# An attention block with adapters: V weighed in 64x32 tiles, natural order of heads, the projection's weight turned on VectorE, layer norm weights loaded by rows

## What was changed

In pass V, `v_bd` (blocks of two heads with zeros between them, 128x64) becomes `v_heads` (64x32 blocks, no zeros): 128 matmuls of 64 rows by 32 columns for a tile instead of 64 of 128 by 64. The probabilities have four buffers instead of two; groups 2 and 3 are turned in a row and then all heads are weighed. The result is in natural order, so the projection's weight is loaded like the other weights, and DVE turns it (in `prep`) instead of PE. The layer norm's weights are loaded as rows of 32 elements and turned once by DVE.

```diff
@@ load_columns
-                with nc.allow_non_contiguous_dma(reason="layer norm weights by square"):
-                    for a in range(NB):
-                        sp.dma_start(ln_cols[a * SQ:(a + 1) * SQ, n, :],
-                                     (q_w, q_b, k_w, k_b)[n].rearrange("(m j) -> j m", j=SQ)).then_inc(cols_in, 16)
+                for a in range(NB):
+                    sp.dma_start(ln_raw[a * SQ:(a + 1) * SQ, n, :],
+                                 (q_w, q_b, k_w, k_b)[n].rearrange("(m j) -> m j", j=SQ)).then_inc(cols_in, 16)
@@ load_w
-                elif p == O:
-                    for g in range(4):
-                        src = w_out.rearrange("n (c g d) -> n g c d", g=4, d=DH)[bass.ds(b * P, P), g, :, :]
-                        sp.dma_start(w_raw[:, g * KC * DH:(g + 1) * KC * DH].rearrange("p (c d) -> p c d", d=DH), src).then_inc(w_loaded, 16)
@@ tensor: prep, tail
             def prep(p, b):
-                if p == V or isinstance(b, int) and b == KC:
+                if isinstance(b, int) and b == KC:
                     turn_w(p + 1, b)
 
             def tail(p, t, i, u):
                 if p == V:
+                    turn_probs(t, 2)
+                    turn_probs(t, 3)
                     pe.wait_ge(v_spread, t + 1)
-
                     pe.wait_ge(tr_ready[1 - u], uses(V, i + u) + 1)
 
-                    def weigh_v(g):
-                        pe.wait_ge(pT_ready[g % 2], 2 * t + g // 2 + 2)
+                    def weigh_v(half):
+                        for w in range(2):
+                            pe.wait_ge(pT_ready[w], 2 * t + half + 2)
+                        pe.sem_inc(weigh_begun, 1)
                         for s in range(2):
                             for n in range(4):
-                                hp = 4 * g + n
-                                col = hp // 2 % 4 * P + s * S
-                                last = nc.tensor.matmul(xps[2 + hp // 8][S * (hp % 2):S * (hp % 2) + S, col:col + S],
-                                                        v_bd[:, s, hp, :], pT_sb[:, g % 2, n, s * S:(s + 1) * S], start=True, stop=True)
-                        last.then_inc(pT_used[g % 2] if g < 3 else turned[u], 1)
-
-                    for g in range(4):
-                        if g > 0 and g < 3:
-                            turn_probs(t, g + 1)
-                        weigh_v(g)
+                                for g, two in ((2 * half, 0), (2 * half + 1, 1), (2 * half + 1, 0), (2 * half, 1)):
+                                    rows = slice(two * S, (two + 1) * S)
+                                    last = nc.tensor.matmul(xps[2 + two][DH * g:DH * g + DH, n * P + s * S:n * P + s * S + S],
+                                                            v_heads[rows, s, 4 * g + n, :], pT_sb[rows, g, n, s * S:(s + 1) * S], start=True, stop=True)
+                        return last
+
+                    weigh_v(0)
+                    weigh_v(1).then_inc(turned[u], 1)
@@ scalar: copy_probs, tail
-                if g >= 2:
-                    act.wait_ge(pT_used[g % 2], (2 * t if g % 2 == 0 else t) + 2)
-                elif g == 0:
-                    act.wait_ge(pT_used[0], 2 * t + 1)
-                elif not (isinstance(t, int) and t == 0):
+                if g == 0 and not (isinstance(t, int) and t == 0):
                     act.wait_ge(turned[1 - u], uses(V, i + u) + 1)
-                nc.scalar.activation(pT_sb[:, g % 2, :, :].rearrange("p a n -> p (a n)"), xps[g % 2][:, :], ACT.Copy).then_inc(pT_ready[g % 2], 1)
+                nc.scalar.activation(pT_sb[:, g, :, :].rearrange("p a n -> p (a n)"), xps[g % 2][:, :], ACT.Copy).then_inc(pT_ready[g % 2], 1)
...
-                    last = nc.scalar.activation(tr_sb[:, 1, 4 * h:4 * h + 4, :].rearrange("p k n -> p (k n)"), xps[2 + h][:, :], ACT.Copy)
+                    last = nc.scalar.activation(tr_sb[:, 1, :, :].rearrange("p (k two) n -> p two k n", two=2)[:, h, :, :],
+                                                xps[2 + h][:, :].rearrange("p (k n) -> p k n", k=HC), ACT.Copy)
@@ vector: step, prep
+                if i == 4 * NT:
+                    dve.wait_ge(cols_in, 64 * NB)
+                    nc.vector.transpose(ln_cols[:, :, :].rearrange("p n m -> p (n m)"), ln_raw[:, :, :].rearrange("p n j -> p (n j)")).then_inc(cols_turned, 1)
...
             def prep(p, b):
-                if p == O and not (isinstance(b, int) and b == KC):
+                if p >= V and not (isinstance(b, int) and b == KC):
                     turn_w(p + 1, b)
                 split_w(p + 1, b)
@@ gpsimd: build_alibi
-                    nc.gpsimd.memset(v_bd[:, :, :, :], 0.0).then_inc(alibi_step, 1)
-
```

More of the change, by code:

```diff
@@ L63, in adaln_attention_ffn @@
     COLUMN_TILES = {t: n for n, t in enumerate(t for t in range(GT) if t not in ADAPTER_TILES)}
-    assert R2 <= KC * P // 32 and HEADS <= KC * P // 32 and S * 2 == P and FCH * 3 == D + AG and 4 * R2 == P and 2 * MAXR == P and NG == 4
+    assert KC * NB == SQ and R2 <= KC * P // 32 and HEADS <= KC * P // 32 and S * 2 == P and FCH * 3 == D + AG and 4 * R2 == P and 2 * MAXR == P and NG == 4
     assert OB == 2 and E * OB == NT and KC == 2 * HC
@@ L123, in adaln_attention_ffn @@
         x_in = sb("x_in", [P, 3, HC, P], F32, cond)
-        over_act = sb("over_act", [P, 5 * D - 3 * HC * P], F32, cond)
+        over_act = sb("over_act", [P, 5 * D - 3 * HC * P - 4 * KC * NB], F32, cond)
+        ln_raw = sb("ln_raw", [P, 4, KC * NB], F32, cond)
         x_tr = sb("x_tr", [P, 3, HC, P], F32, cond)
@@ L167, in adaln_attention_ffn @@
         attn = ExitStack()
-        v_bd = sb("v_bd", [P, 2, HEADS // 2, 2 * DH], F32, attn)
-        pT_sb = sb("pT_sb", [P, 2, 4, P], F32, attn)
+        v_heads = sb("v_heads", [P, 2, HEADS // 2, DH], F32, attn)
+        pT_sb = sb("pT_sb", [P, 4, 4, P], F32, attn)
         attn.close()
@@ L198, in adaln_attention_ffn @@
         ids_packed = sem("ids_packed")
-        ids_in, ident_ready, cols_in, cols_scaled, consts_ready = (
-            sem(n) for n in ("ids_in", "ident_ready", "cols_in", "cols_scaled", "consts_ready"))
+        ids_in, ident_ready, cols_in, cols_turned, cols_scaled, consts_ready = (
+            sem(n) for n in ("ids_in", "ident_ready", "cols_in", "cols_turned", "cols_scaled", "consts_ready"))
         x_loaded, xT_stored, xT_loaded = ([sem(f"{n}{r}") for r in range(3)] for n in ("x_loaded", "xT_stored", "xT_loaded"))
@@ L218, in adaln_attention_ffn @@
                              "exp_ready", "sum_ready", "rsum_ready", "probs_ready", "pT_done"))
-        pT_ready, pT_used = sem2("pT_ready"), sem2("pT_used")
-        alibi_step, v_spread = sem("alibi_step"), sem("v_spread")
+        pT_ready = sem2("pT_ready")
+        alibi_step, v_spread, weigh_begun = sem("alibi_step"), sem("v_spread"), sem("weigh_begun")
         res_loaded, out_stored = (sem2(n) for n in ("res_loaded", "out_stored"))
@@ L233, in adaln_attention_ffn @@
             sem(n) for n in ("ag_done", "ag_ready", "gate_step", "gate_exp", "a_ready", "aT_done", "aT_ready"))
-        from_one_pe = [*turned, *c_turned, *pT_used]
+        from_one_pe = [*turned, *c_turned]
         from_one_act = [*cT_ready, *tr_ready, *pT_ready]
@@ L1116, in mid @@
                 if isinstance(t, int) and t == 0:
-                    act.wait_ge(alibi_step, HEADS + 5)
+                    act.wait_ge(alibi_step, HEADS + 4)
                 else:
@@ L1123, in mid @@
                 for s in range(2):
-                    pairs = v_bd[:, s, :, :].rearrange("p (g m) d -> p g m d", g=4)
+                    pairs = v_heads[:, s, :, :].rearrange("p (g m) d -> p g m d", g=4)
                     for two in range(2):
-                        last = nc.scalar.activation(pairs[two * S:(two + 1) * S, :, :, two * DH:(two + 1) * DH],
+                        last = nc.scalar.activation(pairs[two * S:(two + 1) * S, :, :, :],
                                                     heads[s * S:(s + 1) * S, :, :, two, :], ACT.Copy)
@@ L1212, in _ @@
             over_steps(step, nothing)
-            dve.wait_ge(cols_in, 64 * NB)
+            dve.wait_ge(cols_turned, 1)
             nc.vector.tensor_scalar(ln_cols[:, 0:2, :], ln_cols[:, 0:2, :], SCALE, None, ALU.mult).then_inc(cols_scaled, 1)
@@ L1254, in softmax @@
                 if isinstance(t, int) and t == 0:
-                    dve.wait_ge(alibi_step, HEADS + 5)
+                    dve.wait_ge(alibi_step, HEADS + 4)
                     for w in range(2):
@@ L1492, in build_alibi @@
                 if part == 0:
-                    nc.gpsimd.memset(v_bd[:, :, :, :], 0.0).then_inc(alibi_step, 1)
                     for s in range(2):
-                        pool.wait_ge(alibi_step, s + 1)
+                        if s:
+                            pool.wait_ge(alibi_step, s)
                         nc.gpsimd.iota(rel[s * S:(s + 1) * S, :], pattern=[[1, S]], base=0, channel_multiplier=-1,
```

(8 more changed lines are left out.)

## What the kernel has to compute

```python
c    = einsum('bsi,boi->bso', x, weight[adapter_ids])          # expert weight of each sequence
q,k,v = split(clip(c @ w_qkv.T, -8, 8))
q, k = layer_norm(q, q_w, q_b), layer_norm(k, k_w, k_b)        # 32 heads of 32 features
scores = where(causal, q @ k.T * scale + alibi, -inf)          # per head, 64x64
attn   = softmax(scores) @ v
x = x + attn @ w_out.T
x = x + x @ (w_ffn @ w_base).T ...                             # base layer, LoRA, FFN with ranks by gate
```

## Where the time went without the edit

| | |
|---|---|
| time, median of 3 runs | 1622.51 us (1622.36 to 1628.0) |
| the profiled execution's own time / its span | 1621.11 us / 1619.3 us |
| PE busy, share of the span | 1576.5 us (97%) |
| DVE, ACT, POOL busy | 1043.6 (64%), 570.0 (35%), 386.0 us (24%) |
| chain that ended last, by engine | PE 88%, DVE 3%, DMA 3%, SP's queue 2%, issue 2% |

### One profiled run, no edit

How to read it: one execution, slowest core, us unless ns; L and a number is a source line. 1 busy time by engine, 2 the same in 40 slices (tenths; PEclk the granted TensorE clock), 3 DMA queues, 4 the chain that set the end, 5 groups by cost and what they waited for, 6 DMA issues and landing times.

```text
span 1619.3 us, 33907 instructions
## 1 busy us (share of the span) xinstructions
PE 1576.5 (97%) x11562; PEld 1394.4 (86%) x11562; DVE 1043.6 (64%) x1810; ACT 570.0 (35%) x1005; POOL 386.0 (24%) x266
## 2 busy tenths in 40 slices
PE   7999799999999999999999999999999999999998
PEld 6999799998777778777888888878888999999998
DVE  6878688885988988898777778653333332333333
ACT  5766577764111111111555555531111112111110
POOL 0020212213221542121333343321222222111110
PEclk9999899999999999999999999999999999999999
DMA  8886776764344344444766655456555555455542
GB/s 288 256 294 222 170 235 221 236 211 137 98 124 130 91 123 111 130 104 120 153 127 126 125 117 118 106 160 178 168 168 138 116 150 97 99 127 127 115 118 82
DMA packets 495106, 243.50 MB, mean 150 GB/s; under 512 B 415260, under 2 KB 431644, under 8 KB 494500
## 3 DMA queue, kind: packets, MB, share of 16 engines
q1 hardware_dynamic: 495012, 242.22, 56.8%
HBM read 178.95 MB, written 63.20 MB: 150 GB/s over the span
## 4 chain that ended last, share of the span: by engine, by line
PE 88%; DVE 3%; DMA 3%; SPq 2%; issue 2%; ACT 1%; POOL 0%; DVEq 0%; ACTq 0%
PE acc L825 56%; PE acc L701 13%; PE wps L825 7%; PE xps L810 2%; PE xps L918 2%; PE xps L799 2%; PE xps L680 2%; DMA cT_d<-cT_sb 1%; SPq L388 1%; DMA x_in<-in_x 1%; PE wps L680 1%; PE acc L898 1%; DVE tr_sb L1318 1%; PE wps L690 1%; PE xps L671 1%
## 5 line engine op out<-in xcount | busy, mean ns | idle before, releaser
L825 PE MATMUL acc<-w_hi,act_hi 128*128 128x512 f32 (+2 forms) x1280 | 497.5, 389 | 9.6 <-DVE nat L1293 5.2
L825 PE MATMUL acc<-w_hi,act_lo 128*128 128x512 f32 (+2 forms) x1280 | 491.8, 384 | 0.0
L825 PE MATMUL acc<-w_lo,act_hi 128*128 128x512 f32 (+2 forms) x1280 | 490.5, 383 | 0.0
L1487 POOL TENSOR_TENSOR act_lo<-act_raw,act_hi 128x1024 fp32r<-128x1024 f32 x91 | 230.3, 2531 | 688.4 <-ACT act_hi L1008 688.4
L701 PE MATMUL acc<-wc,x_st 128*128 x2048 | 308.3, 297 | 1.8 <-DVE wc L1158 1.1
L825 PEld LDWEIGHTS acc<-w_hi,act_hi 128*128 128x128 f32 x1280 | 240.8, 188 | 64.6 <-DVE nat L1293 9.0
L825 PEld LDWEIGHTS acc<-w_hi,act_lo 128*128 128x128 f32 x1280 | 240.9, 188 | 46.4
L825 PEld LDWEIGHTS acc<-w_lo,act_hi 128*128 128x128 f32 x1280 | 241.0, 188 | 43.6
L701 PEld LDWEIGHTS acc<-wc,x_st 128*128 128x128 f32 x2048 | 268.7, 190 | 8.2 <-issue 3.9
L1481 POOL TENSOR_TENSOR c_sum<-c_sum,c_part 128x256 f32<-128x256 f32 x64 | 64.6, 1009 | 320.3 <-DVE c_sum L1187 320.3
L1318 DVE TENSOR_TENSOR tr_sb<-tr_sb,ln_cols 128x1024 f32<-128x1024 f32 x64 | 128.8, 2013 | 2.2
(11 more groups left out here) (151 smaller groups left out, 2239.7 us busy)
## 6 DMA issues: line engine op xcount, KB each, us to landing
wc_raw<-in_L_cond_weight SPq DMA_DIRECT2D x128, 256.0 KB, 4.3
x_tr<-xT_d SPq DMA_DIRECT2D x96, 256.0 KB, 3.6
act_raw<-cT_d SPq DMA_DIRECT2D x48, 512.0 KB, 4.0
gl_st<-g_d SPq DMA_DIRECT2D x64, 136.5 KB, 2.7
x_in<-in_x SPq DMA_DIRECT2D x32, 256.0 KB, 4.4
xT_d<-x_tr SPq DMA_DIRECT2D x32, 256.0 KB, 3.7
cT_d<-cT_sb SPq DMA_DIRECT2D x64, 128.0 KB, 3.7
w_raw<-in_L_attn_w_qkv SPq DMA_DIRECT2D x64, 128.0 KB
```

Of the source, the lines that this page charges most:

```text
L825: last = nc.tensor.matmul(dst, a[:, u, k, :], w[:, k, cols], start=(k == 0 and n == 0), stop=(close and k == KC - 1 and n == 2))
L1487: nc.gpsimd.tensor_tensor(act_lo[:, u, :, :], act_raw[:, u, :, :], act_hi[:, u, :, :].bitcast(F32), ALU.subtract).then_inc(act_lo_ready[u], 1)
```

## Expected

PE was taken to bound both places the change acts, save for waits others cause. 1622.5 us, less 11 for the layer norm's loads, plus 7 for pass V, gave 1618.5 us; predicted 1618 us, range 1603 to 1634.

## Timing with the edit

Run time went up by 0.87%.

The changed kernel takes 1639.44 us (median of 4 runs, 1637.06 to 1641.7), the kernel before in the same comparison 1623.38 us: ratio 1.0087, 95% interval 1.0071 to 1.0103. It is slower by 16.1 us, and outside the range that was forecast (1603 to 1634).

A forecast was written before the change was run, and what follows sets the result against it.

The forecast's parts named there:

- The layer norm's loads: Expert products: four-byte weight loads hold up their transfers, losing 11.9 us; loading by rows brings about 11 us back.
- The smaller matmuls: Pass V: 128 smaller matmuls replace 64 of 128x64, taking about the same time, so no change counted.
- The turns in a row: Pass V: turning two groups in a row saves PE about 0.8 us in a tile preparing no weight.
- The late copies: Pass V, weight-preparing tiles: ScalarE splits the weight before copying groups 2 and 3; scores come 2.1 us later.
- The turns taken off TensorE: Pass V, tiles that prepare a weight: PE is spared 1.04 us of turns, which DVE does instead.
- The failed step: Pass V sum: seven weight-preparing tiles lose 15 us, nine others gain 7; 8 us lost, less 1 for the first block.
- the way to the faster side: Pass V: ScalarE's late copies are hidden, so the pass gains about 6 us, time 1605 us; faster given 0.37.
- The way to the slower side: Pass V: the small matmuls run only two at a time, time 1645 us; slower given 0.18.

## Review

### Why the prediction was wrong

The forecast was 1618 us and no change that matters; the kernel takes 1639.4 us against 1623.4 us. The main cause is one order on ScalarE: in every second tile of pass V the split of the projection's weight stands ahead of the copies of probability groups 2 and 3, and since the change that split waits for VectorE, which turns the weight only after softmax and clip. TensorE then waits 2.4 us in each of seven tiles (16.8 us in all), and the granted clock falls behind the wait. Copying ahead of the split, with nothing else changed, took the ratio from 1.0087 to 0.9939.

**The layer norm's loads.** Forecast: the transfers of four bytes held up the expert products for 11.9 us, and 11 us would return. With the loads by rows alone the kernel gained 8.7 us. The mechanism was right, the size too large: the stretch of half work that these transfers made closed fully (162 instructions in 20 us in place of 73), but TensorE's busy time in it rose by 8.4 us only (from 11.6 to 20.0 us), and in the 181 us from 200 us on it was busy 177.0 us where it had been 179.2 us.

**The smaller matmuls.** Forecast: twice as many, but no change. Nothing speaks against it: the 128 of 64 by 32 run in 1.99 us, in four tiles of the array in turn, each 0.22 us long and one started every 14 ns, as 128 score matmuls do in 2.01 us. This agrees with the Trainium skill, "TensorEngine Tiling (Array Packing)", section "Key Properties", by which different tiles load and multiply in parallel.

**The turns in a row.** Forecast: 0.8 us saved in a tile that prepares no weight. With TensorE turning the weight again such tiles take 18.2 us, where they took 19.0 us before. That is the forecast number; it holds the smaller matmuls as well, which no run timed apart.

**The late copies.** Forecast: the scores of a tile that prepares a weight come 2.1 us later, seven tiles lose 15 us. With ten idle products put into each of TensorE's waits, so that the delay stays and the clock does not fall, such a tile takes 20.9 us against 19.1 us before, 1.8 us more. The links are in the trace in the order forecast: normalizing ends, the clip, two turns in 1.30 us, the split, the copies.

**The turns taken off TensorE.** Forecast: 1.04 us spared in a tile that prepares a weight. With the copies ahead of the split such a tile takes 18.35 us, and with TensorE turning the weight 18.40 us: TensorE waits 0.77 us for the last normalizing instead.

**The failed step** is the sum, "Seven such tiles lose 15 us, nine others gain 7". It took the others to run as if nothing had happened before them, and so put the clock behind the wait at nothing. In the trace of the changed kernel the seven tiles that prepare a weight take 14.8 us more than before, and the seven behind them, which should have gained 0.8 us each, take 9.9 us more. Behind each of the seven waits the granted clock falls, to 0.50 to 0.76 in the lowest 5 us, where before it is 1.00 through the whole pass. In one pair the clock was 0.50 for 5 us behind the wait, the scores took 3.37 us in place of 2.32 us, and the tile that should have gained 0.8 us took 20.4 us in place of 19.0 us. Ten idle products put into each wait, which change nothing in its cause, brought such tiles to 18.2 us and the ratio from 1.0087 to 1.0050. Pass V lost 24.7 us where the forecast had 7 us; the clock took 6 us by the ratios and at most 14.6 us by the traces, and the range left no room for it.

The Trainium skill, "TensorE: Matmul & The Clock Gate", section "HAM oscillation — how this bites in real kernels", tells of a loop whose waits throw TensorE back to half its clock in each round. The waits there are longer than the 2.5 us here; in kind the traces agree: the granted clock falls behind each of the seven waits, and stays at 1.00 behind six of the seven that are filled (behind the first, where another wait of 1.3 us follows, it is 0.81).

**Also forecast** was the way to the faster side, with the late copies hidden under the weighing of groups 0 and 1. They are not: that weighing takes 1.1 us, and the copies are done 3.5 us after its start. The way to the slower side, small matmuls that run only two at a time (1645 us), came near the measured time but is not what happened: they run in 1.99 us.

### What to carry to other kernels

When an operation moves from one engine to another, look up which in-order engine reads its result, and what stands behind that reader in its list: here 1.3 us of turns on VectorE, busy 64% of the span, held up copies that had nothing to do with them, and a change of order without any change of work was worth 24 us. Price a new wait of a dense TensorE together with the clock behind it, by the granted clock of the stretches after it. When several edits come together, time the harmless ones alone: here all but VectorE's turns were worth 15.6 us.

### What the runs showed of the hardware

After a wait of 2.5 us between two stretches of small matmuls the granted clock stood at 0.50 (1.2 GHz) for 5 us; products of 128x512 then started every 0.43 us in place of 0.23 us. It fell behind all seven such waits of the pass (1.9 to 2.5 us). Filling them with products kept it at 1.00 (2.4 GHz) behind six of the seven.

Small matmuls of 64 by 32 in four tiles of the array in turn start every 14 ns: 128 in 1.99 us, of which the last one takes 0.22 us, leaves 1.77 us for 127 steps. Sixteen of 128 by 64 take 0.69 us, 31 ns a step by the same sum.

The sixteen loads of four-byte pieces, 1024 pieces each by the kernel, are 16,384 packets and 64 KB in all (with rows in their place the kernel's packets fell from 495,106 to 479,237), and cost 8.7 us in a stage whose other transfers are of 128 and 256 KB.
